# Expert tiles by gathers and a slot table instead of scattered rows

## What was changed

The scatters into the experts' slots, the padding fill and `xe_d` go. The normalized rows are stored in order to `xn_d`. A table of all slots (token number and probability) is made from one-hot products on TensorE: for each group of 8 token columns VectorE compares each slot's tile and row with a counter, GpSimd multiplies the tile's one-hot by token number and by probability, and TensorE adds up 64 products of 128x128 by 128x144. In the loop SyncE copies a tile's two columns of the table to `meta`, and GpSimd gathers the tile's 128 rows by these token numbers from `xn_d`, three tiles ahead. ScalarE loads one table set with both Exp and Ln ahead of the preparation, and its order in chunk 0 changes. The loads of w1, w3 and w2 move: half of w1 early, w2 and w3 within the preparation, the other half of w1 when the table is ready.

```diff
-            sp.wait_ge(S["pad_ready"], 3)
-            sp.dma_start(xe_d.rearrange("(t p) c -> p t c", p=P),
-                         pad.rearrange("p (o c) -> p o c", o=1).to_broadcast([P, FTP, ROWW])).then_inc(S["pad_put"], 16)
+            for e in range(HELD):
+                load_up(e, w1, w1_in)
+            sp.wait_ge(S["pad_ready"], 1)
+            sp.dma_start(xn_d[TOK:TOK + P, :], pad).then_inc(S["xn_put"], 16)
+            xn_v = xn_d[0:TOK, :].rearrange("(q j p) d -> q p j d", p=P, j=TPC)
+            for q in range(NCH):
+                sp.wait_ge(S[f"ln_rows{q % 2}"], TPC * (q // 2 + 1))
+                sp.dma_start(xn_v[q], row[:, TPC * q:TPC * q + TPC, 0:D]).then_inc(S["xn_put"], 16)
...
+                if c == 0:
+                    for h in range(2):
+                        sp.wait_ge(S[f"xs_put{h}"], 16 * NT // BATCH)
+                    sp.wait_ge(S["xn_put"], 16 * (NCH + 1))
+                if c < NCH // 2:
+                    for e in (2 * c, 2 * c + 1):
+                        load_down(e)
+                else:
+                    if c == NCH // 2:
+                        sp.wait_ge(S["inv_step"], NGRP)
+                    for e in (2 * c - NCH, 2 * c - NCH + 1):
+                        load_up(e, w3, w3_in)
...
-            sp.wait_ge(S["xe_put2"], 16 * NT)
-            load_tile(0, 0, 0)
-            load_tile(1, 1, 1)
-            load_w2()
+            sp.wait_ge(S["tab_ready"], 1)
+            for e in range(HELD, E):
+                load_up(e, w1, w1_in)
+            for j in range(4):
+                if j >= 2:
+                    sp.wait_ge(meta_in[j % 2], 16)
+                load_meta(j, j, j % 2)
...
# GpSimd
-            for t in range(NT):
-                scatter(xe_d, pos_1, t, S[f"xe_put1{t // (NT // 2)}"])
-            po.wait_ge(S["xs_put0"], 16 * NT // BATCH)
...
-                for t in tiles:
-                    scatter(xe_d, pos_2, t, S["xe_put2"])
+            for g in range(NGRP):
+                shape, at = [P, GRP, FTP], GRP * g % NT
+                po.wait_ge(S["oh_e_done"], g + 1)
+                po.tensor_tensor(oh_b[g][:, :, 0, :], oh_b[g][:, :, 1, :],
+                                 idp1[:, at:at + GRP].rearrange("p (t o) -> p t o", o=1).to_broadcast(shape),
+                                 ALU.mult).then_inc(S["oh_i_done"], 1)
+                po.wait_ge(S["oh_i_done"], g + 1)
+                po.tensor_tensor(oh_b[g][:, :, 1, :], oh_b[g][:, :, 1, :],
+                                 prf[:, g * GRP // NT, at:at + GRP].rearrange("p (t o) -> p t o", o=1).to_broadcast(shape),
+                                 ALU.mult).then_inc(S["oh_b_done"], 1)
+
+            def gather(j, slot, parity):
...
+                po.indirect_dma_start(xr[:, parity, :], None, xn_d[:, :],
+                                      bass.IndirectOffsetOnAxis(ap=meta.bitcast(U32)[:, slot, 0:1], axis=0)).then_inc(xr_in[parity], 16)
...
                     ins.then_inc(S["hc_done"], 1)
+                    gather(SPI * c + 3 + s, (s + 3) % SPI, (s + 1) % 2)
                     add_expert(expert_turn(c, s), SPI * c + s, s, s % 2)
# ScalarE
             ac.activation(rn, var, ACT.Sqrt, scale=float(D)).then_inc(S["sqrt_done"], 1)
+            ac.preload_act_table_set("natural_log_exp_and_others")
...
             for c in range(NCH):
-                if c + 1 < NCH:
+                if 0 < c and c + 1 < NCH:
                     take_u(c + 1)
                 softplus_abs(c)
                 softplus_exp(c)
-                if c + 1 < NCH:
+                if 0 < c and c + 1 < NCH:
                     take_x(c + 1)
                 softplus_ln(c)
+                if c == 0:
+                    take_u(1)
+                    take_x(1)
# VectorE: tile_hot for all groups and row_hot(0), row_hot(1) ahead of the chunks, two row_hot in chunks 2 to 4
+            def row_hot(g):
+
+                shape = [P, GRP, P]
+                if g >= 2:
+                    ve.wait_ge(S["inv_step"], g - 1)
+                ve.tensor_tensor(oh_a[g % 2], iota128.rearrange("p (o j) -> p o j", o=1).to_broadcast(shape),
+                                 low[:, GRP * g:GRP * g + GRP].rearrange("p (t o) -> p t o", o=1).to_broadcast(shape),
+                                 ALU.is_equal).then_inc(S["oh_a_done"], 1)
...
             for c in range(NCH):
                 prepare(c)
+                if c == NCH - 3:
+                    slot_table()
# TensorE
+            def invert(g):
+
+                pe.wait_ge(S["oh_a_done"], g + 1)
+                pe.wait_ge(S["oh_b_done"], g + 1)
+                for t in range(GRP):
+                    ins = pe.matmul(py[:, 0:2 * FTP], oh_a[g % 2][:, t, :], oh_b[g][:, t, :, :].rearrange("p a j -> p (a j)"),
+                                    start=(g == 0 and t == 0), stop=(g == NGRP - 1 and t == GRP - 1))
+                ins.then_inc(S["inv_step"], 1)
...
                 project_delta(c)
                 if c == 0:
                     turn_rows(1)
+                if 0 < c <= NGRP // 2:
+                    invert(2 * c - 2)
+                    invert(2 * c - 1)
```

More of the change, by code:

```diff
@@ L22 @@
 HC = H // P
-ROWW = D + 2
+ROWW = D + 1
 FT = (2 * TOK) // P + E - 1
@@ L39 @@
 CONST_LOADS, CONST2_LOADS = 5, 7
+GRP = 8
+NGRP = 2 * NT // GRP
+HELD = E // 2
 EPS_LN, EPS_NORM = 1e-5, 1e-12
@@ L56, in program @@
         xs_d = dram("xs_d", [TOK, D + 1])
-        xe_d = dram("xe_d", [FTP * P, ROWW])
+        xn_d = dram("xn_d", [TOK + P, D])
         bc_d = dram("bc_d", [NCH, 2 * NS, CH])
@@ L69, in program @@
         w3 = sb("w3", [P, E * KC * H])
+        held = w1[:, HELD * KC * H:E * KC * H]
+        oh_b = [w3[:, g * GRP * 2 * FTP:(g + 1) * GRP * 2 * FTP].rearrange("p (t a j) -> p t a j", t=GRP, a=2)
+                for g in range(NGRP - 1)] + [held[:, 0:GRP * 2 * FTP].rearrange("p (t a j) -> p t a j", t=GRP, a=2)]
+        oh_a = [held[:, (h + 2) * GRP * P - P * GRP // 2:(h + 3) * GRP * P - P * GRP // 2].rearrange("p (t j) -> p t j", t=GRP)
+                for h in range(2)]
+        spare = held[:, 3584:4096]
+        iota128 = spare[:, 0:P]
+        low = spare[:, 128:192]
+        high = spare[:, 192:256]
+        whole = spare[:, 256:320].bitcast(I32)
+        posf2 = spare[:, 320:384]
+        prf = spare[:, 384:448].rearrange("p (a t) -> p a t", a=2)
+        idp1 = spare[:, 448:480]
+        padid = spare[:, 480:481]
         w2x = sb("w2x", [P, NT * ROWW])
@@ L84, in program @@
         meta = sb("meta", [P, SPI, 2])
+        tab = sb("tab", [P, FTP, 2])
         etab = sb("etab", [1, FTP], I32)
@@ L117, in program @@
         hi_c = sb("hi_c", [NB, NCH])
-        prob2 = sb("prob2", [P, NT])
         pos_a = sb("pos_a", [P, NT], U32)
-        pos_1 = sb("pos_1", [P, NT], U32)
-        pos_2 = sb("pos_2", [P, NT], U32)
         xin = ring[:, :, :, :].rearrange("p a b c -> p (a b c)").rearrange("p (t c) -> p t c", c=D)
@@ L137, in program @@
         lg = cut(NT * 16).rearrange("p (t c) -> p t c", c=16)
-        pad = cut(ROWW)
+        pad = cut(D)
         dsb = cut(D)
@@ L206, in program @@
         rows_ps = [(fa[0][:, :], fb[0][:, :]), (pb[:, 0:512], pb[:, 512:1024])]
-        x_ps = [fa[1], py]
+        x_ps = [fa[1][:, 0:CH // 2], fa[1][:, CH // 2:CH]]
+        inv = py[:, 0:2 * FTP].rearrange("p (a j) -> p a j", a=2)
         delta_ps = [fb[1], pt]
-        names = """passed x_in0 x_in1 const_in const2_in pad_ready pad_put w13_in w2_in ln_stats ln_var ln_sd ln_rows0 ln_rows1
+        names = """passed x_in0 x_in1 const_in const2_in pad_ready xn_put w13_in w2_in ln_stats ln_var ln_sd ln_rows0 ln_rows1
         ln_tr ln_ev ln_mm ln_lgt ln_back acc_ready acc_put pool_const dve_const small_tr small_cp cp_ready norm_sq
         norm_sqrt norm_ready sqrt_v sqrt_done chain masks_ready ranks_ready gap_ready exp_gap probs_ready pos_ready
-        ffn_pos_ready pool_step xs_put0 xs_put1 xe_put10 xe_put11 xe_put2 aneg_exp xs_in0 xs_in1 pr_tr pr_ut pr_os pr_x
+        ffn_pos_ready pool_step xs_put0 xs_put1 oh_a_done oh_e_done oh_i_done oh_b_done inv_step tab_ready aneg_exp xs_in0 xs_in1 pr_tr pr_ut pr_os pr_x
         pr_xd pr_dp0 pr_dp1 pr_dh0 pr_dh1 pr_ab pr_ex pr_ln pr_de pr_du bc_put0 bc_put1 dd_put00 dd_put01 dd_put10
         dd_put11 pr_ids pr_re bc_in dd_in0 dd_in1 exp_done du_put dbu_done scan_done h_ready hc_done sum_done y1_done
-        ytr_done ya_done yb_done idb_done xr_in0 xr_in1 xtr_done xt_done a_done b_done tanh_done s1_done silu_done
+        ytr_done ya_done yb_done idb_done meta_in0 meta_in1 xr_in0 xr_in1 xtr_done xt_done a_done b_done tanh_done s1_done silu_done
         htr_done ht_done w2_done ye_done added""".split()
@@ L221, in program @@
         xr_in = [S["xr_in0"], S["xr_in1"]]
+        meta_in = [S["meta_in0"], S["meta_in1"]]
         block = ctx.enter_context(nc.Block())
@@ L264, in _, with load_up @@
                                  x_v[bass.ds(2 * i + h, 1), :, :, :].rearrange("o p j d -> (o p) j d")).then_inc(x_sem[h], 16)
```

(114 more changed lines are left out.)

## The computation

```python
xn = layernorm(x)                                   # (2, 2048, 256)
# branch 1: sort tokens by nearest cluster mean, project, scan, sort back
buckets = argmax(l2norm(xn) @ l2norm(means).T)
xs = xn sorted by bucket (stable)
x_dbl = xs @ x_proj_weight.T                        # 32 + 16 + 16 columns
delta = softplus(x_dbl[:32] @ dt_projs_weight.T + bias)
h = exp(delta * A) * h + (delta * u) * B            # 256 channels x 16 states, along 2048 tokens
y = sum(h * C) + Ds * u                             # then unsorted
# branch 2: experts, E = 8, H = 512, top 2
logits = xn @ w_gate;  top 2 of 8, probs = softmax(top 2)
out = sum over the two of probs * ((silu(xn @ w1[e]) * (xn @ w3[e])) @ w2[e])
return x + branch1 + branch2
```

## The kernel as it stood

| what | value |
|---|---|
| time, median of 3 | 924.59 us |
| profiled execution: its time, its span | 927.21 us, 925.5 us |
| PE (TensorE) busy | 629.4 us, 68% |
| DVE (VectorE) busy | 683.6 us, 74% |
| ACT (ScalarE) busy | 433.2 us, 47% |
| POOL (GpSimd) busy | 582.8 us, 63% |
| DMA moved | 132.36 MB, 143 GB/s over the span |

### Profiler output for the unedited kernel

The page is one execution under the profiler, slowest core; times in us unless marked ns, Lnnn a source line. Parts: engine busy times, 40 slices in busy tenths (PEclk is TensorE's granted clock), DMA queues, the critical chain, the costliest instruction groups (busy, mean ns, idle before and its releaser), DMA issues. The chain is left out here.

```text
span 925.5 us, 14933 instructions
## 1 busy us (share of the span) xinstructions
PE 629.4 (68%) x4126; PEld 379.2 (41%) x4127; DVE 683.6 (74%) x869; ACT 433.2 (47%) x877; POOL 582.8 (63%) x365
## 2 busy tenths in 40 slices
PE   3720212059469887889788888978869978878870
PEld 2410111024235454545455555545545545455540
DVE  5887001047448999999999999999999999999110
ACT  2310001069746565547556655655655755654320
POOL 3727777700005766787787778687778777778432
PEclk9755555555579999989999988999998999999995
DMA  7999733238685545746545644654664655572322
GB/s 220 295 344 346 250 108 126 103 115 251 242 242 136 121 104 115 154 81 148 131 101 117 157 101 101 154 107 95 155 129 87 154 119 108 123 149 34 46 29 23
DMA packets 91451, 132.36 MB, mean 143 GB/s; under 512 B 23081, under 2 KB 71681, under 8 KB 89121
## 3 DMA queue, kind: packets, MB, share of 16 engines
q1 hardware_dynamic: 69744, 105.45, 40.8%
q0 software_dynamic: 19488, 26.31, 16.7%
q10 hardware_dynamic: 2192, 0.28, 0.2%
HBM read 83.08 MB, written 48.91 MB: 143 GB/s over the span
## 5 line engine op out<-in xcount | busy, mean ns | idle before, releaser
L500 POOL TENSOR_TENSOR ring<-ring,bc 128x1024 f32<-128x1024 f32 x128 | 322.3, 2561 | 190.3 <-DVE state L995 190.3
L991 DVE TENSOR_TENSOR_SCAN ring<-ring,state,pb 128x512 f32<-128x512 f32 x256 | 313.8, 1268 | 9.1
L1192 PE MATMUL py<-w2x,pool 128*128 x568 | 153.1, 416 | 31.8 <-ACT late L634 23.4
L616 ACT ACTIVATE ring<-late,aneg 128x512 f32<-128x512 f32 x256 | 164.1, 719 | 1.1 <-issue 0.5
L980 DVE TENSOR_TENSOR pb<-fb,bc 128x1024 f32<-128x1024 f32 x128 | 157.3, 1229 | 3.0
L1179 PE MATMUL fa<-w,pool 128*128 x284 | 140.8, 620 | 6.2 <-issue 5.1
L474 POOL DMA_INDIRECT out_dram<-pool,meta x71 | 111.5, 1571 | 48.3 <-issue 28.4
L1192 PEld LDWEIGHTS py<-w2x,pool 128*128 128x128 f32 x568 | 110.4, 205 | 60.3 <-issue 46.2
L1179 PE MATMUL fb<-w,pool 128*128 x284 | 133.9, 593 | 0.0
L1142 PE MATMUL py<-ring,fold 128*32 128x128 f32 x2048 | 69.4, 276 | 23.3 <-POOL ring L500 22.6
L1006 DVE SCALAR_TENSOR_TENSOR pool<-pool,fa 128x512 f32<-128x512 f32 x71 | 48.4, 682 | 46.6 <-ACT pool L672 44.3
(11 more groups left out here) (210 smaller groups left out, 647.4 us busy)
## 6 DMA issues: line engine op xcount, KB each, us to landing
late<-dd_d SPq DMA_DIRECT2D x256, 128.0 KB
bc<-bc_d SPq DMA_DIRECT2D x72, 256.0 KB
xe_d<-bc SPq DMA_DIRECT2D x1, 9288.0 KB, 38.3
pool<-xe_d SPq DMA_DIRECT2D x71, 128.0 KB
w<-in_L_ffn_w_dram SPq DMA_DIRECT2D x16, 512.0 KB
ring<-in_L_attn_x_dram SPq DMA_DIRECT2D x8, 512.0 KB, 4.8
out_dram<-ring SPq DMA_DIRECT2D x8, 512.0 KB
dd_d<-pool SPq DMA_DIRECT2D x8, 512.0 KB
```

The costliest lines, as they stand in the source:

```text
L500: ins = po.tensor_tensor(r, r, c_rows, ALU.mult)
L616: ins = ac.activation(ring[:, g % RING, n, :], dd[:, g % 2, 0, :], ACT.Exp, scale=aneg[:, NH * g + n:NH * g + n + 1])
L991: ve.tensor_tensor_scan(r, r, pb[:, CH * m:CH * m + CH], state[:, NH * g + n:NH * g + n + 1], ALU.mult, ALU.add).then_inc(S["scan_done"], 1)
L1192: ins = pe.matmul(py[:, 0:D], ht[:, P * k:P * k + P], w2[:, bass.ds(e * (HC * D) + D * k, D)], start=(k == 0), stop=(k == HC - 1))
```

## Expected

The prediction saw neither bytes nor arithmetic binding where the change acts, but scatters stalling the preparation, and VectorE setting the loop's 8.96 us step. It summed 925 - 56 - 8 + 8 to about 868 us, between 846 and 893.

## Measured

Run time went up by 19.1%.

The changed kernel takes 1,103.41 us (median of 8 runs, 1,098.19 to 1,106.13) against 925.3 us for the kernel before (8 runs): a ratio of 1.1915, 95% interval 1.189 to 1.194. It is 19% slower; the forecast was 6% faster.

The account below looks back on a forecast made before the run.

Parts of the forecast that it names:

- the average just fits, and lags reach TensorE's folds: plus 8 us in all: In the loop, a 1.26 us gather per step fits GpSimd's spare 2.57 or 0.20 us on average; lags cost 8 us.
- The standstill: In the preparation, other engines stall while GpSimd issues 64 expert-row scatters; removing them helps it end near 196, not 252 us.
- the strongest doubt that the prediction named: The scatters don't cause the standstill, which stays, while products and GpSimd's lag are added: about 940 us; slower had chance 0.07.
- The products on TensorE: In the preparation, TensorE gains 64 products for the slot table, estimated at 0.3 to 0.4 us each, about 22 us.
- eight chunks of 8 us from 110 us on: In the preparation, eight chunks of about 8 us plus 22 us of products end near 196 instead of 252 us: minus 56.
- The start of the loop: Between preparation and loop, the start no longer waits for 4 MB of w2 and two tiles: minus 8 us.

## Looking back

### Why the prediction was wrong, and where it was right

**The main cause.** In the loop the changed kernel issues each tile's gather on GpSimd behind that step's two multiplications, and these wait for VectorE's scan unit. This closes a ring: scan unit, multiplication (4.66 us), gather (2.8 us to land), transpose, the down-projection of the tile before, up-projection, tanh, silu, and the scan unit two steps later, which stands behind that silu in VectorE's order. It takes 14.5 to 15.4 us from a unit's end to the silu in the first steps of the loop, while VectorE comes to it after 9.0 us. VectorE waits there some 6 us in every second step, and two steps take 24.0 us instead of 2 x 8.96; behind the first eight steps, with the scan's adds in the ring too, 25.3 us in the mean. The loop grew from 579.5 to 790.0 us, more than the whole loss of 172.2 us. With the gather moved ahead of the step's multiplications and nothing else changed the kernel took 910.2 us instead of 1,103.4, and the loop 605.0 us; between the two multiplications it took 996.2 us, and behind the expert's add 1,161.8 us.

**The step that failed: "the average just fits, and lags reach TensorE's folds: plus 8 us in all".** The prediction compared the time that a gather takes GpSimd (1.26 us) with the time that GpSimd has to spare in a step (2.57 us, or 0.20 us in a step with a scan's add). That asks whether there is room for the work, and not when the result is needed. It never followed one tile from the gather to the silu and back. In the kernel before, SyncE loaded the tile once its buffer was free, without waiting for GpSimd's multiplications; the change put it behind those of the unit two steps earlier. "Three tiles ahead" in the code sounds like much slack, but the gather of step s feeds the silu two steps on, so one unit of 9.0 us lies between, against a path of 14.5 us and more. Measured: plus 210.5 us in the loop, where the forecast had plus 8.

**The size was off too.** With the gather ahead of the multiplications, when the long way round is gone, the loop still takes 25.5 us more than before, not 8. GpSimd needs 10.76 us in a step with a scan's add and 7.76 us in one without, 9.26 us in the mean; the steps of the kernel before took 9.14 us in the mean, so the average explains only about 7 us. The prediction left out that the expert's add waits for the scan's add to land (1.14 and 1.36 us in two such steps). Behind such steps the gather comes late (TensorE waits 1.80 us for its rows in the turn that was followed), and ScalarE waits for the adds too (2.00 us). How the rest divides stays open.

**The standstill was read rightly.** The prediction held that the 64 scatters into the experts' slots kept the other engines still between 110 and 196 us, and that the preparation would end near 196 us instead of 252. It ended at 192.0 us. The kernel before without these scatters (and so without the experts' part of the result), all its other work kept, ended its preparation at 176.2 us and took 847.7 us, 77 us less than before. How the scatters hold the other engines back stays open. That the standstill has another cause and stays, the strongest doubt that the prediction named, is out.

**The products on TensorE** were put at 22 us, by an estimate that named no row. They are 25.8 us of busy time in the trace, and TensorE waits 18.4 us more for VectorE's row one-hots. The sum had eight chunks of 8 us from 110 us on, which end at 174 us without the products; the kernel before without its scatters ended its preparation at 176.2 us. Against that the preparation of the changed kernel ends 15.8 us later (192.0 us), not 22. That is the net of these products, their waits, the saved table loads and the moved weight loads, which no run separates.

**The start of the loop** was put at minus 8 us and came out at plus 18.8 us: from the end of the preparation to the end of the first unit the kernel before takes 23.4 us and the changed one 42.2 us. SyncE issues six expert weight loads (3 MB) from 192.4 us on, and the first loads of the table's columns behind them on the same queue:

```profile
192.39 7.88 SPq L284 DMA_DIRECT2D w<-in_L_ffn_w_dram  x6
200.31 12.13 SPq L355 DMA_DIRECT2D meta<-tab  x4
...
212.12 1.01 POOL L503 DMA_INDIRECT pool<-xn_d,meta  x1 [84.65 <-DMA meta<-tab]
...
215.03 0.66 PE L1261 MATMUL pt<-ident,pool 128*128 128x128 f32 x2 [30.20 <-DMA pool<-xn_d,meta]
```

One such column load lands after 11.0 us, against 1.7 us in the median, and the first gather waits until 212.12 us. But TensorE's first transposes wait in the program for all of w1 and w3 as well. Of the last eight weight loads none landed in under 10.7 us, and the last started at 199.8 us, so they would have held TensorE until some 210.5 us anyway; it started at 215.03 us. The prediction counted the 4 MB of w2 that leave the loop's start, and not the half of w1 and the quarter of w3 that the change puts there. No run moved them.

### What to carry to other kernels

When a transfer moves to another engine's queue, don't ask only whether that engine has time for it. Write down what stands ahead of it in that queue, what that waits for, and follow the result until it comes back to the same engine: if the way round is longer than the steps it spans, the loop runs at the speed of the ring, however idle every engine looks. A circle of waits in the profile, each engine waiting for the next, is a hint and no proof: with the gather ahead of the multiplications the same circle stands in the waits, only smaller (VectorE waits 85 us for tanh instead of 238). Follow one turn in the timeline. The remedy may be the order of two lines.

### What the runs showed of the hardware

The granted clock of TensorE in the loop fell from 0.97 to 0.83 of full speed. Within one turn of the ring (stretches of the kernel after: us, busy us of PE, PEld, DVE, ACT, POOL with counts, PEclk, DMA share, GB/s) it looks like this:

```profile
306.00:314.20 8.20, 1.22 (x34) 0.82 (x33) 8.02 (x10) 1.02 (x3) 7.26 (x4) 0.85 0.05 16
314.20:317.60 3.40, 3.38 (x9) 2.84 (x10) 1.13 (x2) 0.37 (x1) 2.16 (x2) 0.50 0.50 69
318.00:324.00 6.00, 5.82 (x48) 3.10 (x47) 2.20 (x3) 4.96 (x11) 4.70 (x3) 0.96 0.34 74
```

TensorE stood almost still for 7 us, then ran its down-projection at 0.50, the level of 1.2 GHz, and after that near 2.4 GHz again. The eight products of the down-projection took 3.62 us there and 1.97 us in a step without the wait. So the wait lengthens the ring itself: 1.65 us of the 15.4 us of this turn are the down-projection at the slower clock.

The scatters cost the preparation almost all of their own time: without the 64 of them (1.26 us each on GpSimd, 81 us in all) it ended 77 us earlier, though TensorE, ScalarE and VectorE take no part in them, and DMA engines were busy only to a third meanwhile (share 0.30 and 0.35). In the kernel before, a copy on ScalarE started at 154.56 us, some 30 us after the transposes that it waits for had ended by the trace (124.10 us); why is not shown.
